# Earlier w1 and b1 loads and splits, weight finishing shared between ScalarE and VectorE, and the beta2 additions moved, in a four-stage transformer block

## The diff under test

w1 and b1 are loaded right behind the first two groups of x, on a semaphore of their own, and split on that semaphore. The copy of rf moves to a function of its own (`repeat_rf`), which runs, with `prepare_route`, between the angles and the cosine products of the prologue. Of the copies in `finish_weights`, ScalarE takes five (wot, the first part of wqkv, w2t, wqf, wkf), and VectorE keeps four and does them behind the second layer norm's statistics of the prologue instead of at its end. TensorE's wait for the finished weights moves to behind the first `residual`. GpSimd's eight beta2 additions leave the prologue: four run in iteration 0 and four in iteration 1.

```diff
@@ -301,14 +301,14 @@
...
-        weights_in = sem("weights_in")
+        weights_in, w1_in = sem("weights_in"), sem("w1_in")
         consts_ready = sem("consts_ready")
...
         setup_dve = sem("setup_dve")
         setup_pe = sem("setup_pe")
-        w_split_ready = sem("w_split_ready")
+        w_split_ready, qkv_part_ready = sem("w_split_ready"), sem("qkv_part_ready")
         weights_ready = sem("weights_ready")
...
@@ -369,16 +369,16 @@
...
         def _(sp):
-            loads = [(w1_nat[:, :, 0:NQ], fw1.rearrange("(c p) k -> p c k", p=P)),
-                     (w2_nat[:, :], fw2), (wr_nat[:, :], wr), (rf_nat[:, :], rf)]
+            loads = [(w2_nat[:, :], fw2), (wr_nat[:, :], wr), (rf_nat[:, :], rf)]
             loads += [(gb[:, n, :], v.partition_broadcast(P)) for n, v in enumerate((gamma1, beta1, gamma2, beta2, fb2))]
...
             for q in range(2):
                 sp.dma_start(x_all[:, q * GT:(q + 1) * GT, :], rows(x_in, q * GT)).then_inc(x_loaded[0], 16)
+            sp.dma_start(w1_nat[:, :, 0:NQ], fw1.rearrange("(c p) k -> p c k", p=P)).then_inc(w1_in, 16)
+            with nc.allow_non_contiguous_dma("b1 lies along the partitions once"):
+                sp.dma_start(w1_nat[:, :, NQ:NQ + 1], fb1.rearrange("(c p k) -> p c k", p=P, k=1)).then_inc(w1_in, 16)
             for dst, src in loads:
                 sp.dma_start(dst, src).then_inc(weights_in, 16)
-            with nc.allow_non_contiguous_dma("b1 lies along the partitions once"):
-                sp.dma_start(w1_nat[:, :, NQ:NQ + 1], fb1.rearrange("(c p k) -> p c k", p=P, k=1)).then_inc(weights_in, 16)
...
@@ -498,6 +498,16 @@
...
                         write_rows(idx, s * 2 * GT + q * GT + t, rows_all[:, i * 2 * GT + q * GT + t, :], xs_written[i % 2])
+            def add_beta2(part):
+
+                if part == 0:
+                    pool.wait_ge(x_loaded[0], 32)
+                    pool.wait_ge(x_loaded[1], 16 * (NG - 2))
+                for b in range(part * NG // 2, (part + 1) * NG // 2):
+                    t = slice(b * GT, (b + 1) * GT)
+                    ins = g.tensor_tensor(xb_all[:, t, :], x_all[:, t, :], gb[:, BE2, :].unsqueeze(1).broadcast_to([P, GT, C]), ALU.add)
+                ins.then_inc(row_ready, 1)
+
             def first_block(i, head, tail, late):
...
@@ -514,6 +524,9 @@
...
                 if late:
                     root("n", -1)
+                if tail and i < 2:
+                    add_beta2(i)
+                if late:
                     if i > 1 and tail:
...
@@ -523,17 +536,8 @@
...
                         send_pair(i - 2, 1)
                 if head and not tail:
-                    pool.wait_ge(weights_in, 16 * 14)
+                    pool.wait_ge(weights_in, 16 * 12)
                     g.tensor_tensor(gb[:, B2, :], gb[:, B2, :], gb[:, BE1, :], ALU.add).then_inc(row_ready, 1)
-                    pool.wait_ge(x_loaded[0], 32)
-                    pool.wait_ge(x_loaded[1], 16 * (NG - 2))
-                    toks = []
-                    for b in range(NG):
-                        t = slice(b * GT, (b + 1) * GT)
-                        toks.append(step.mark(g.tensor_tensor(xb_all[:, t, :], x_all[:, t, :],
-                                                              gb[:, BE2, :].unsqueeze(1).broadcast_to([P, GT, C]), ALU.add)))
-                    step.after(toks[-1])
-                    pool.sem_inc(row_ready, 1)
...
@@ -661,6 +665,11 @@
...
                         act.wait_ge(angle_ready, nth(i, q, 2))
                         a(ct[q][:, :, :], rt[q][:, :, :], ACT.Sin, bias=half_pi[:, 0:1], scale=-TWO_PI).then_inc(cos_ready, 1)
+                if head and not tail:
+                    act.wait_ge(setup_pe, 1)
+                    a(wot[:, :], F[:, 2, 3 * C:4 * C], ACT.Copy)
+                    a(wqkv_part[0][:, :], F[:, 2, 0:3 * C], ACT.Copy).then_inc(qkv_part_ready, 1)
+                    a(w2t[:, :, :].rearrange("p a b -> p (a b)"), F[:, 1, :], ACT.Copy).then_inc(weights_ready, 1)
                 if late:
...
@@ -670,6 +679,10 @@
...
                 if head:
                     normalised("a", 1, tiles_of(sm), lambda q, t: sm[q][:, t:t + 1, :], za_ready)
+                if head and not tail:
+                    act.wait_ge(setup_pe, 3)
+                    a(wqf[:, :], TA[0][:, :], ACT.Copy)
+                    a(wkf[:, :], TA[1][:, :], ACT.Copy).then_inc(weights_ready, 1)
                 if tail:
...
@@ -770,9 +783,7 @@
...
             v.tensor_copy(identb[:, :], ident[:, :]).then_inc(setup_dve, 1)
             def split_weights():
-                dve.wait_ge(weights_in, 16 * 14)
-                v.tensor_copy(rf_rep[:, :, :], rf_nat[:, :].unsqueeze(1).broadcast_to([M, H, DH])).then_inc(setup_dve, 1)
-
+                dve.wait_ge(w1_in, 32)
                 split = w1_split
...
@@ -800,21 +811,22 @@
...
                 v.tensor_copy(split[:, :, k6 + 2:k6 + 3], rest_b).then_inc(w_split_ready, 1)
+            def repeat_rf():
+
+                dve.wait_ge(weights_in, 16 * 12)
+                v.tensor_copy(rf_rep[:, :, :], rf_nat[:, :].unsqueeze(1).broadcast_to([M, H, DH])).then_inc(setup_dve, 1)
+
             def finish_weights():
-                dve.wait_ge(setup_pe, 1)
-                v.tensor_copy(w1k[:, :], F[:, 0, :].bitcast(BF16)[:, 0:FF])
-                v.tensor_copy(w2t[:, :, :].rearrange("p a b -> p (a b)"), F[:, 1, :])
-                step.after(MARK(v.tensor_copy(wqkv_part[0][:, :], F[:, 2, 0:3 * C])))
-                v.tensor_tensor(wqkv_part[1][:, :], F[:, 2, 0:3 * C], wqkv_part[0][:, :].bitcast(F32), ALU.subtract)
-                v.tensor_copy(wot[:, :], F[:, 2, 3 * C:4 * C])
-                v.tensor_copy(wrt[:, :], F[:, 3, 0:NE])
+                dve.wait_ge(setup_pe, 2)
                 v.scalar_tensor_tensor(rf_block[:, :, :], F[:, 3, P:P + M].unsqueeze(1).broadcast_to([P, H, M]), TURN,
                                        head_mask[:, :].unsqueeze(2).broadcast_to([P, H, M]), ALU.mult, ALU.mult)\
                     .then_inc(setup_dve, 1)
-                dve.wait_ge(setup_pe, 2)
-                v.tensor_copy(wqf[:, :], TA[0][:, :])
-                v.tensor_copy(wkf[:, :], TA[1][:, :]).then_inc(weights_ready, 1)
+                v.tensor_copy(wrt[:, :], F[:, 3, 0:NE])
+                v.tensor_copy(w1k[:, :], F[:, 0, :].bitcast(BF16)[:, 0:FF])
+                dve.wait_ge(qkv_part_ready, 1)
+                v.tensor_tensor(wqkv_part[1][:, :], F[:, 2, 0:3 * C], wqkv_part[0][:, :].bitcast(F32), ALU.subtract)\
+                    .then_inc(weights_ready, 1)
...
@@ -972,6 +984,9 @@
...
                         step.after(tok[q])
                         magnitude(rt[q][:, :, :], rt[q][:, :, :]).then_inc(angle_ready, 1)
+                if head and not tail:
+                    repeat_rf()
+                    prepare_route()
                 if ranked is not None:
...
@@ -993,6 +1008,8 @@
...
                         step.after(tok[q])
                     ln_stats("a", lambda q, t: sm[q][:, t, :])
+                if head and not tail:
+                    finish_weights()
                 if tail:
...
@@ -1030,8 +1047,8 @@
...
                             dve.wait_ge(x_kept, nth(i, q, -2))
                             dve.wait_ge(xf_ready, nth(i, q, -2))
-                        elif q == 0:
-                            dve.wait_ge(row_ready, 2)
+                        if q == 0 and i % 2 == 0:
+                            dve.wait_ge(row_ready, i // 2 + 2)
                         v.tensor_tensor(xn[q][:, :, :], x1b[q][:, :, :], xb_all[:, pair_tiles(i, 0, q), :], ALU.add).then_inc(xn_ready, 1)
...
@@ -1091,9 +1108,6 @@
...
                     given = add_up(i - 1)
                     give(i - 1, given)
-                if head and not tail:
-                    finish_weights()
-                    prepare_route()
...
@@ -1406,22 +1420,22 @@
...
-            pe.wait_ge(weights_in, 16 * 14)
+            pe.wait_ge(weights_in, 16 * 12)
             pe.wait_ge(consts_ready, 1)
-            pe.wait_ge(setup_dve, 2)
+            pe.wait_ge(setup_dve, 1)
             pe.wait_ge(w_split_ready, 1)
...
                 tr(F[:, 1, c * P:(c + 1) * P], w2_nat[:, c * P:(c + 1) * P], ident[:, :])
                 tr(F[:, 2, c * P:(c + 1) * P], w_nat[:, c, :], ident[:, :])
-            tr(F[:, 3, 0:NE], wr_nat[:, :], ident[0:NE, 0:NE])
+            tr(F[:, 3, 0:NE], wr_nat[:, :], ident[0:NE, 0:NE]).then_inc(setup_pe, 1)
+            pe.wait_ge(setup_dve, 2)
             mm(F[:, 3, P:P + M], rf_rep[:, :, :].rearrange("m h d -> m (h d)"), ident[0:M, 0:M], start=True, stop=True)\
...
             mm(TA[0][:, :], w_nat[:, 0, :], rfb, start=True, stop=True)
             mm(TA[1][:, :], w_nat[:, 1, :], rfb, start=True, stop=True).then_inc(setup_pe, 1)
-            pe.wait_ge(weights_ready, 1)
...
@@ -1488,6 +1502,8 @@
...
                         pe.wait_ge(row_ready, 1)
                     residual(i, 0, late)
```

(2 more changed lines are left out.)

## What the kernel has to compute

```python
def quantum_circuit(v):
    return jnp.cumprod(jnp.cos(v), axis=-1)

def attn_a(x):                                    # B 8, T 512, C 128, H 16, dk 8, nq 16
    xh = x.reshape(B, T, H, dk)
    attn_out = quantum_circuit(xh).reshape(B, T, C)
    x1 = layer_norm(x + attn_out, gamma1, beta1)
    q = quantum_circuit(x1[..., :nq])
    h = einsum('btq,fq->btf', q, w1) + b1         # w1 512 x 16
    ffn_out = einsum('btf,cf->btc', relu(h), w2) + b2
    return layer_norm(x1 + ffn_out, gamma2, beta2)

x = x + attn_a(layernorm(x))
x = x + moe(layernorm(x), Wr, W1, W2)             # top 2 of 8 experts, sorted rows
x = x + attn_b(layernorm(x), wq, wk, wv, wo, rf)  # random features: cos and sin
x = x + moe(layernorm(x), Wr, W1, W2)
```

## Baseline

| | before |
|---|---|
| time, median of 3 runs | 754.59 us (751.73 to 756.32) |
| profiled execution: its own time | 757.34 us |
| profiled execution: span | 755.6 us |
| busy TensorE matmul / VectorE / ScalarE / GpSimd | 497.8 / 447.4 / 357.8 / 392.4 us |

### One profiled run, no edit

The page is one execution under the profiler, slowest core; times in us unless marked ns, Lnnn a source line. Parts: engine busy times, 40 slices in busy tenths (PEclk is TensorE's granted clock), DMA queues, the critical chain, the costliest instruction groups (busy, mean ns, idle before and its releaser), DMA issues.

```text
span 755.6 us, 10769 instructions
## 1 busy us (share of the span) xinstructions
PE 497.8 (66%) x3472; PEld 384.2 (51%) x3475; DVE 447.4 (59%) x1608; ACT 357.8 (47%) x579; POOL 392.4 (52%) x491
## 2 busy tenths in 40 slices
PE   0037678281203999995478888889964139999950
PEld 0015345161203999994354565646642129999940
DVE  3775788634601454553489999999963504554525
ACT  3204777353101454551397877877751114645510
POOL 4521424877773677765011225644554735777650
PEclk9999588585555999998699999999976559999985
DMA  7992000111111334342200000100000113343319
GB/s 189 420 429 94 0 1 6 39 43 34 54 54 48 95 103 137 109 123 69 81 29 29 29 29 30 55 16 19 30 30 29 54 49 89 105 140 106 95 43 332
DMA packets 33628, 65.50 MB, mean 87 GB/s; under 512 B 7592, under 2 KB 17072, under 8 KB 31536
## 3 DMA queue, kind: packets, MB, share of 16 engines
q1 hardware_dynamic: 22672, 39.22, 15.2%
q0 software_dynamic: 10912, 25.74, 10.9%
HBM read 28.45 MB, written 36.49 MB: 86 GB/s over the span
## 4 chain that ended last, share of the span: by engine, by line
PE 42%; DVE 22%; POOL 11%; issue 10%; ACT 8%; DMA 4%; SPq 2%; POOLq 0%; DVEq 0%
PE TB L1442 16%; POOL xs_dram L488 8%; PE F L1433 4%; PE F L1435 4%; PE F L1434 4%; PE TA L1428 3%; DVE pair L1248 2%; PE F L1592 2%; ACT pair L641 2%; ACT sm L641 1%; PE TB L1682 1%; DVE x_all L1262 1%; PE TA L1649 1%; DVE ct L988 1%; DMA w_nat<-in_L_attn_a_b 1%
## 5 line engine op out<-in xcount | busy, mean ns | idle before, releaser
L554 POOL DMA_INDIRECT y_dram<-pair,scatter_idx x128 | 128.6, 1005 | 56.4 <-issue 41.7
L1442 PE MATMUL TB<-ew,hid 128*128 128x128 f32 x1024 | 119.6, 275 | 0.0
L1442 PEld LDWEIGHTS TB<-ew,hid 128*128 128x128 f32 x1024 | 116.9, 192 | 0.4 <-ACT hid L690 0.4
L690 ACT ACTIVATE hid<-F 128x1024 f32<-128x1024 f32 x64 | 65.7, 1027 | 88.7 <-PE F L1435 88.7
L821 DVE CAST xt_part<-TA 128x512 fp32r<-128x512 f32 x32 | 22.1, 692 | 124.2 <-PE TA L1428 124.2
L488 POOL DMA_INDIRECT xs_dram<-features,slot_idx x64 | 65.1, 1017 | 24.2 <-issue 19.3
L488 POOL DMA_INDIRECT xs_dram<-row_buf,slot_idx x64 | 63.9, 999 | 20.9 <-issue 20.9
L1428 PE MATMUL TA<-ident,pair 128*128 128x128 f32 x128 | 20.2, 282 | 60.9 <-DMA pair<-xs_dram,gather_all 60.9
L1433 PE MATMUL F<-xt_part,ew_part 128*128 128x512 f32 x128 | 54.8, 428 | 3.0 <-DVE xt_part L822 3.0
L1435 PE MATMUL F<-xt_part,ew_part 128*128 128x512 f32 x128 | 51.9, 406 | 0.0
L1434 PE MATMUL F<-xt_part,ew_part 128*128 128x512 f32 x128 | 51.4, 402 | 0.0
(11 more groups left out here) (307 smaller groups left out, 1233.8 us busy)
## 6 DMA issues: line engine op xcount, KB each, us to landing
xs_dram<-features SPq DMA_DIRECT2D x16, 1056.0 KB, 23.6
ew<-in_L_ffn_W SPq DMA_DIRECT2D x32, 256.0 KB, 3.1
y_in<-y_dram SPq DMA_DIRECT2D x16, 256.0 KB, 2.9
features<-y_dram SPq DMA_DIRECT2D x16, 256.0 KB, 5.4
x_all<-in_L_attn_a_x SPq DMA_DIRECT2D x8, 256.0 KB, 6.2
y_dram<-pair,scatter_idx POOLq DMA_INDIRECT x128, 2.2
out_dram<-x_all SPq DMA_DIRECT2D x8, 256.0 KB, 6.2
xs_dram<-features,slot_idx POOLq DMA_INDIRECT x64, 2.3
```

Source lines behind the costliest of these rows:

```text
L554: g.indirect_dma_start(y_dram[:, :], bass.IndirectOffsetOnAxis(scatter_idx[s][:, t:t + 1], 0), expert_out[s][:, t, :], None).then_inc(scat ...
L690: a(hid[s][:, 2 * half:2 * half + 2, :], F[:, 2 * half:2 * half + 2, :], ACT.Gelu).then_inc(eh_ready, 1)
L1442: ins = mm(dst[:, t * P:(t + 1) * P], hidden(c, t), w(c), start=(t == 0 and c == 0 and not onto), stop=(t == GT - 1 and c == 3))
```

## Expected

The prediction took the chain of waits in the first 100 us, with no engine full, as the bound. Gains of 4.5 to 5, 7 to 8 and about 12 us, about 24, less about 6, net 18: 736.5 us, range 730 to 744.

## On the chip

Run time went down by 2.3%.

| | before | after |
|---|---|---|
| time, median of the runs | 754.36 us (751.73 to 756.32, 4 runs) | 738.09 us (735.77 to 738.27, 4 runs) |
| ratio after / before | | 0.9765, 95% interval 0.9741 to 0.9788 |
| profiled execution: its own time | 757.34 us | 738.27 us |
| profiled execution: span | 755.6 us | 736.5 us |
| busy TensorE matmul / VectorE / ScalarE / GpSimd | 497.8 / 447.4 / 357.8 / 392.4 us | 497.6 / 442.4 / 359.9 / 391.4 us |

The kernel became 16.3 us faster by the medians; the two profiled executions lie 19.1 us apart. The busy times hardly changed (VectorE has 5 us less), so most of the gain is waiting that went away.

What follows compares the result with a forecast made beforehand.

Steps and rivals of the forecast that it cites:

- Time saved in the first 100 us comes off the end nearly whole: First 100 us, no engine full: everything later hangs on the chain of waits, so savings there come off the total nearly whole.
- The early load of w1 and b1: Prologue: the split of w1 and b1 fits into VectorE's 8.58 us idle time, gaining 4.5 to 5 us.
- The additions hold VectorE up in the prologue: Prologue, 30.75 to 42 us: VectorE's stretch needs about 4 us without the eight beta2 additions; 7 to 8 us gained.
- The weight finishing: Prologue's end: with copies inside waits, TensorE's transposes of the first circuit values come directly behind the split; about 12 us gained.
- What is given back: Iterations 0 and 1: each four moved additions last about 5.4 us, 2 to 4 us of it lost; together about 6.
- The net sum: Whole kernel: about 24 us earlier, about 6 us given back, net 18 us, giving 736.5 us.
- The strongest way to the other side: Small loads land no sooner; moved additions and ScalarE copies cost more than the prologue gains: about 760 us; slower chance 0.02.

## Looking back

### Why the prediction was right, and where its sum was off

The forecast was 736.5 us (730 to 744) against 754.6; the kernel took 738.09 us, in the range.

The main cause is that work which delayed TensorE's transposes of the first circuit values left the chain of waits ahead of them: in the two profiles they start at 32.51 us instead of 56.94. It is shown by undoing. With the weight finishing, the late load of b1 and the additions in the prologue put back together, the whole gain is gone (753.49 us, ratio to before 0.9994). The largest part by itself is the weight finishing (746.86 us with that alone put back, 8.8 us of the gain), then the early load of b1 (740.70 us with that alone put back, 2.6 us, with intervals that just overlap; the first transposes moved by 3.1 us); moving the beta2 additions is close to neutral (739.47 us with that alone put back, 1.4 us, within the interval).

- **Time saved in the first 100 us comes off the end nearly whole: right.** When iteration 2 of the first stage starts, the changed kernel is 18.6 us ahead in the two profiles, at the first row scatter of the routing 18.7, and over the span 19.1. Nothing behind that stage absorbs it.
- **The early load of w1 and b1: the mechanism was right, the term too large.** VectorE was to split these weights inside an idle time, for a forecast gain of 4.5 to 5 us. In the two profiles VectorE's cosine products start 4.3 us earlier (20.98 and 16.69 us), but with b1 put back to the end of the loads the first transposes moved by 3.1 us only: the last load landed at 14.20 us in that run and at 15.30 in the profile of before. One profile's landing time was taken for a fixed one.
- **The additions hold VectorE up in the prologue: right.** Forecast 7 to 8 us; with all eight put back into the prologue of the changed kernel, the first transposes start 7.6 us later. VectorE completes one operation per addition while GpSimd adds, with 64 elements or with 512: eight beside eight additions in 10.70 us, where an operation of 64 elements takes 1.25 us instead of about 0.17. The Trainium skill's page "SBUF — State Buffer", section "SBUF: two separate sides", says that GpSimd and VectorE (in a two-port mode, or with two inputs in SBUF against a GpSimd operation that reads SBUF) take one shared pair of ports under an exclusive lock, held for the whole instruction, so that the other "fully blocks"; the trace agrees, with one operation per addition, and 1.34 us for each addition on average. The same section keeps DMA apart from the engines' ports, and the trace agrees here too: beside DMA traffic of 429 GB/s, without additions, a pair of 64-element operations takes 0.35 us.
- **The weight finishing: the mechanism was right, the term 2 us too large.** Forecast about 12 us. Put back alone it costs 10.2 us at the first transposes, which had waited for VectorE's copies (2.9), TensorE's two products with the feature matrix (3.8), two more copies (1.3) and the first residual (2.2). In the profile of before that residual took 4.0 us, and the extra 2 us were counted as a gain of the change. Its four matmuls ran there at the lower of TensorE's two clock levels: in the same trace the same four take 4.07 us at 80.41 us, at a granted clock of 0.50 (1.2 GHz), and 2.1 us at 66.03 us, at 1.00 (2.4 GHz). The sharing with ScalarE, the earlier place and TensorE's later wait were put back together; what each of them is worth alone is not shown.
- **What is given back: right in sum, and the split is now known.** The moved additions were to cost 2 to 4 us in each of the first two iterations, 6 together. With the additions left out of the changed kernel (731.57 us), iteration 0 is 2.15 us shorter and iteration 1 3.6, 5.8 together. In iteration 0 the additions begin 1.1 us before VectorE has its input, and hold up two of its operations; in iteration 1 they begin behind two more powers, when VectorE is already at work on its input, and hold up four.
- **The net sum was somewhat too large, by the landing of b1 and the pace of the first residual.** Forecast 24 us gained and 6 given back, 18 net; measured 16.3. The three prices at the first transposes (b1, weight finishing, additions) are 3.1 + 10.2 + 7.6 = 20.9 us, of which 6 are given back: about 15 us. The kernel with all three put back starts iteration 2 14.6 us later than the changed one, and takes 15.4 us more (753.49 against 738.09).
- **The strongest way to the other side did not happen.** It was that the small loads land no sooner and the moved work holds up the chain. The loads of w1 and b1 were there before VectorE had finished the first statistics at 6.7 us, so the split followed without a wait, and ScalarE's copies fell into its waits for TensorE and VectorE.

### What to carry to other kernels

Setup work that only a later stage needs belongs into the waits of a latency-bound prologue, on whichever engine is idle there: here one operation after another across VectorE and TensorE was worth 8.8 us, though the engines were far from full. An engine off the critical path can still cost the one that is on it: count how many VectorE operations start while GpSimd works on SBUF operands, not how many elements they have (here a pair of them lost 2.15 us, with 64 elements or with 512), and put such GpSimd work where VectorE waits anyway (the same four additions cost 0.4 us in iteration 0 where they began 3.3 us before VectorE's first operation on the new rows, and 2.15 us where they began 1.1 us before it). When a sum is read from one profile, landing times of loads and the clock of the first matmuls are samples: here two such terms, 1 us and 2 us, were in the profile and not in the gain.

### What was not expected of the hardware

- One VectorE operation per GpSimd addition, even with a 64-element operation against a 512-element one: VectorE gets a turn only between two additions. A pair of its operations then takes 2.15 us more than alone, at both sizes: 2.50 us against 0.35 with 64 elements, 3.43 against 1.28 and 2.90 against 0.75 with 512. Only `tensor_tensor` and `tensor_scalar` operations met the additions here. The additions themselves take little longer beside short operations (10.70 us for eight, beside six operations of 64 elements and two of 512; 5.13 us for four with VectorE mostly waiting), and more beside long ones (6.21 us for four, beside four of 512).
- The same four matmuls of the first residual took 4.0 us in one profile and 2.1 in others while the row of granted clock reads 1.00 in both. Busy time by window, in the kernel before and in the one with all three put back (window, length, busy us of TensorE matmul, its weight load, VectorE, ScalarE and GpSimd, granted clock, DMA share, GB/s):

```profile
53.00:57.00 4.00, 4.00 (x5) 0.99 (x6) 2.67 (x23) 0.00 (x0) 1.29 (x3) 1.00 1.03 433
```

```profile
51.50:53.60 2.10, 2.08 (x4) 0.59 (x4) 2.10 (x19) 0.00 (x0) 0.00 (x0) 1.00 1.05 443
```

```profile
66.00:68.10 2.10, 2.10 (x7) 0.58 (x6) 0.96 (x4) 1.46 (x3) 0.00 (x0) 1.00 0.03 8
...
80.40:84.50 4.10, 4.07 (x4) 1.00 (x4) 3.85 (x18) 1.82 (x6) 0.00 (x0) 0.50 0.00 0
```

In the kernel without the additions the first record, of 1.00, begins at 28.35 us, between the first two matmuls of the residual, and the pace changes there: that pair takes 1.53 us, the next 1.12:

```profile
27.34 1.53 PE L1492 MATMUL TB<-features,ident 128*128 128x512 f32 x2
28.79 1.12 PE L1493 MATMUL TB<-gb,features 1*128 1x512 f32 x2
```

So the 4.0 us are four matmuls at the lower level (1.2 GHz). TensorE had run the two products for 3.8 us and had then been idle for 1.38 us in both kernels; why its clock had risen by 50.75 us in the one, and in the other not before 62.81, stays open.
